# Second attention: when the products of probabilities and values are issued within a group

**Trace summary.** The page is one execution under the profiler, slowest core; times in us unless marked ns, Lnnn a source line. Parts: engine busy times, 40 slices in busy tenths (PEclk is TensorE's granted clock), DMA queues, the critical chain, the costliest instruction groups (busy, mean ns, idle before and its releaser), DMA issues. The chain is left out here.

```text
span 2776.1 us, 40683 instructions
## 1 busy us (share of the span) xinstructions
PE 2093.6 (75%) x15058; PEld 1333.4 (48%) x15066; DVE 1730.6 (62%) x4843; ACT 1029.4 (37%) x2059; POOL 378.9 (14%) x377
## 2 busy tenths in 40 slices
PE   3767667675279988888888888888888888456682
PEld 1323333232256666666666666666666665312230
DVE  6455464645657778777777787777776766541124
ACT  1433424333043443444444434444444443111112
POOL 1001010100011011111110111010011110024453
PEclk9676767767689999999999999999999999778886
DMA  4002030100311211221112222111121110579997
GB/s 139 1 31 84 1 99 1 61 1 31 120 60 47 55 53 40 79 77 39 54 31 57 68 93 70 39 50 55 37 84 54 39 31 8 213 257 302 320 271 229
DMA packets 66554, 234.90 MB, mean 85 GB/s; under 512 B 10496, under 2 KB 19840, under 8 KB 55488
## 3 DMA queue, kind: packets, MB, share of 16 engines
q1 hardware_dynamic: 40464, 163.49, 16.0%
q0 software_dynamic: 13024, 41.49, 7.4%
q10 hardware_dynamic: 12880, 27.41, 3.1%
HBM read 212.04 MB, written 42.88 MB: 92 GB/s over the span
## 5 line engine op out<-in xcount | busy, mean ns | idle before, releaser
L479 ACT ACTIVATE region<-ps 128x512 f32<-128x512 f32 (+3 forms) x408 | 238.7, 600 | 554.9 <-PE ps L919 328.0
L860 PE MATMUL ps<-heavy 128*128 128x256 f16 (+1 forms) x4096 | 367.5, 247 | 44.2 <-issue 21.9
L860 PEld LDWEIGHTS ps<-heavy 128*128 128x128 f16 x4096 | 320.8, 98 | 127.4 <-issue 54.0
L888 PE MATMUL ps<-region 128*128 128x512 f32 (+1 forms) x1024 | 342.1, 462 | 27.6 <-ACT region L584 26.0
L413 POOL TENSOR_TENSOR region<-region,mhalf 128x10 f32<-128x10 f32 (+1 forms) x80 | 149.7, 1871 | 1327.3 <-DVE region L1318 1327.3
L598 ACT ACTIVATE region<-ps,region 128x512 f32<-128x512 f32 x256 | 178.5, 697 | 256.7 <-DVE region L1375 256.2
L932 PEld LDWEIGHTS ps<-region 128*128 128x128 f32 x2048 | 254.3, 194 | 38.7 <-issue 30.4
L932 PE MATMUL ps<-region 128*128 128x128 f32 x2048 | 271.3, 279 | 0.5 <-DVE region L1396 0.4
L573 ACT ACTIVATE region<-ps,region 128x128 f32<-128x128 f32 x512 | 190.1, 473 | 76.6 <-DVE region L1346 76.6
L1375 DVE TENSOR_REDUCE region<-ps 128x1 f32<-128x512 f32 x256 | 175.4, 685 | 63.6 <-PE ps L888 63.6
L679 PE MATMUL ps<-region 32*128 32x384 f16 (+3 forms) x1536 | 143.7, 394 | 88.3 <-DVE region L1233 53.8
(11 more groups left out here) (238 smaller groups left out, 3134.7 us busy)
## 6 DMA issues: line engine op xcount, KB each, us to landing
heavy<-wbd SPq DMA_DIRECT2D x32, 1536.0 KB, 6.3
heavy<-in_w1v1T SPq DMA_DIRECT2D x32, 1536.0 KB, 10.4
heavy<-in_wprojT POOLq DMA_DIRECT2D x32, 512.0 KB, 4.9
region<-in_w2a ACTq DMA_DIRECT2D x29, 512.0 KB, 5.0
wbd<-heavy SPq DMA_DIRECT2D x8, 1536.0 KB, 9.0
region<-in_wkvxT SPq DMA_DIRECT2D x16, 512.0 KB, 3.8
region<-in_w2b ACTq DMA_DIRECT2D x29, 256.0 KB, 5.9
heavy<-in_wbT POOLq DMA_DIRECT2D x4, 1536.0 KB, 11.1
```

Source lines behind the costliest of these rows:

```text
L479: nc.scalar.activation(out, in_, ACT.Copy, scale=scale).then_inc(done, 1)
L860: last = mm(out, xq[:, f // G % 2, q, k, blk], wb[:, f % 2, part, k, c:c + w], start=(n == 0), stop=(n == 7))
L888: return mm(out, uf[:, q, blk], keys, start=True, stop=True)
```

**Old kernel.**

- time, median of 3 runs: 2786.94 us (2781.43 to 2790.04)
- the profiled execution, its own time: 2777.97 us
- its span: 2776.1 us
- TensorE busy in matmuls: 2093.6 us (75%)
- VectorE busy: 1730.6 us (62%)
- ScalarE busy: 1029.4 us (37%)
- GpSimd busy: 378.9 us (14%)

**Task.**

```python
def _gqa(q, k, v):
    scale = 1.0 / np.sqrt(q.shape[-1])
    scores = jnp.einsum('bsghd,btgd->bghst', q, k) * scale
    p = jax.nn.softmax(scores, axis=-1)
    return jnp.einsum('bghst,btgd->bsghd', p, v)
...
q = _ln(fp8_linear(ln_out, wq, ...).reshape(b, s, g, hpg, d), qln_w, qln_b)
k = _ln(fp8_linear(ln_out, wk, ...).reshape(b, s, g, d), kln_w, kln_b)
v = fp8_linear(ln_out, wv, ...).reshape(b, s, g, d)
core = _gqa(q, k, v).reshape(b, s, nh * d)
...
xout = _gqa(qx, kx, vx).reshape(b, s, nh * d)
cat = jnp.concatenate([core, xout], axis=-1)
catq = _div_clamp_fp8(cat, proj_smooth)
return jnp.einsum('bsi,oi->bso', catq, wproj) * (proj_in_scale * proj_w_scale)
```

**Patch.** TensorE issues the product of tile 2 in step 6 instead of step 7, that of tile 3 in step 7 instead of 8, that of tile 4 in step 8 instead of 9, and that of tile 5 in step 9 instead of after it. The products of tiles 6 and 7 stay where they were, on either side of the second units' turn. VectorE's `output(0)`, which needs the product of tile 3 and which the product of tile 4 waits for, moves from step 8, after `normal(7)`, to step 7, after `tile_stats` and before `normal(7)`.

```diff
@@ TensorE, group(it, front)
                     if i in (3, 4):
                         attend_x(i - 3)
-                    if i >= 5:
-                        attend(i - 5)
+                    for k in {5: (0,), 6: (1, 2), 7: (3,), 8: (4,), 9: (5,)}.get(i, ()):
+                        attend(k)
                     if front and i == 0 and shared(f):
                         context(f)
...
                         logits(b - 1)
-                attend(5)
                 if front:
                     unit(f, 0)
                 attend(6)
@@ VectorE, group(it, front)
                     if i in (3, 4):
                         output(i - 1, s["oB_ps"], it * 2 + (i - 2))
-                    if i == 8:
-                        output(0, s["oT_ps"], it * NS + J)
                     if front and i == 0 and shared(f):
                         context_normed(f)
                     if front and i in (1, 2, 6, 7):
                         tile_stats(f, (1, 2, 6, 7).index(i))
+                    if i == 7:
+                        output(0, s["oT_ps"], it * NS + J)
                     if front and i in (3, 8):
                         pair_scales(f, (3, 8).index(i))
```

**Outcome.** Slower: a run takes 1.1% more time than it did.

The changed kernel takes 2819.22 us (median of 4 runs, 2810.43 to 2823.41), the kernel before 2788.49 us beside it: a ratio of 1.0108 with a 95% interval of 1.0074 to 1.0143, slower by about 30 us. The profiled execution took 2815.8 us, its span is 2814.0 us against 2776.1 us.

The account below looks back on a forecast made before the run. The chain to the first units' turn (VectorE's statistics, GpSimd's power, ScalarE's normalisation) was taken as the bound. Delays of 16 + 5 = 21 us, lowered to plus 15 us, gave 2802 us, range 2784 to 2814.

Parts of the forecast that it names:

- TensorE waits ahead of the turn, and the product taken from there saves nothing: First units' turn: TensorE already idles 1.4 us each time for ScalarE's units, so removing a product only lengthens that.
- The second product of step 6 delays the projection, and VectorE with it, in about half of the groups: Step 6: eight more matmuls precede the last key and value projection, so VectorE starts about 0.65 us late.
- VectorE's output ahead of the last scaling costs about 0.3 us in every group: Before the last probabilities' scaling: the first output's 0.74 us cut starts ScalarE's normalisation about 0.3 us later in any case.
- The sum of the two, 21 us: Over 31 groups: about 1.0 us in about 16 and 0.3 us in 15, 16 + 5 = 21 us.
- May spare some slow stretches of its clock: Steps 8 and 9: products moved up fill TensorE's idle time, perhaps sparing slow clock; part of lowering 21 to 15 us.
- The rival forecast: Steps 7 to 9: TensorE paces most groups, one product (1.05 us) saved in half, about 2771 us; chance of faster 0.14.

**Why the prediction was wrong in size and right in direction.**

The prediction was 2802 us, slower by 0.5%, with a range up to 2814 us. The change made the kernel slower by 1.1%, to 2819.22 us: the right sign, half the size, outside the range.

**Main cause.** The kernel is slower for two reasons. The change puts off the next group's first units' turn: 13.9 us over the 31 groups in one trace of the changed kernel, 17.9 us in another. And it lengthens the pause of TensorE ahead of that turn from 1.18 to 1.89 us and opens one of 1.07 us before it; in 13 and 15 of the 31 groups the granted clock then falls to half right behind the turn, in the kernel before in one. The stretch from the turn to the next group's opening took 329.9 and 338.5 us in all instead of 306.7 us. With dummy matmuls (repeated products, their results written over) in these two pauses, and nothing else changed, no low-clock stretch began there, and the time fell from 1.0133 (1.0116 to 1.0151) to 1.0085 (1.007 to 1.01) of the kernel before. In a changed kernel whose second product of step 6 stood behind the projection, filling the pause ahead of the turn alone took the time from 1.0126 (1.008 to 1.0172) to 1.0032 (1.0015 to 1.0049).

**TensorE waits ahead of the turn, and the product taken from there saves nothing: right.** The wait for ScalarE's units grew from 1.18 to 1.89 us per group; its total from 40.3 to 58.7 us. The prediction read the wait before as 1.4 us in each of 28 groups, but one of the 28 waits is 6.9 us long and lies ahead of the first group; the others are about 1.2 us. The product of tile 4, which had stood there, moved to a place where TensorE now idles 1.07 us for VectorE's output.

**The second product of step 6 delays the projection, and VectorE with it, in about half of the groups: right.** In one group VectorE's statistics waited 0.59 us for the projection and began 0.67 us later behind the step's first product than in a like group before; forecast was 0.65 us. With that product issued behind the projection, the sum over the groups of the time from a group's opening to the next units' turn fell by 5.9 us, and the 15 groups that had come 0.8 to 0.9 us late mostly came 0.2 to 0.3 us late.

**VectorE's output ahead of the last scaling costs about 0.3 us in every group: right in size.** The last tile's copy now ends where ScalarE starts the units, with no idle time between. Ten of the other 16 groups came 0.2 to 0.3 us late, and so did most of the 15 later ones once the projection stood ahead of that product. The output was not put back by itself, so this part is read from the trace and not shown by a run.

**The sum of the two, 21 us: somewhat large.** It was 1.0 us in 16 groups and 0.3 us in 15; measured were 0.8 to 0.9 us in 15 and 0.2 to 0.3 us in ten, while five groups were 0.3 to 1.0 us shorter: 13.9 us in the sum, and 17.9 us in a second trace.

**"May spare some slow stretches of its clock": this step failed.** The prediction took 6 us off, partly because products moved up would fill idle time in steps 8 and 9 and so save low clock; no row gave the size of this term. The products moved up filled the pause ahead of the last tile's turn (0.92 us before), but opened one of 1.07 us ahead of the product of tile 4 and lengthened the one ahead of the units' turn to 1.89 us. In the 6 us about the turn of one group TensorE was busy 3.04 us, in a like group before 3.90 us, and then the clock was low. The sign of the term was wrong: filling the two pauses gave back 13 us of time, and the part behind the turn grew by 23.2 us in one trace and 31.8 us in another. The Trainium skill's page "TensorE: Matmul & The Clock Gate", in the section "A second HAM failure mode: psum-queue depth-cycling", tells of a kernel whose brief idle times between groups of matmuls were frequent enough to make the clock swing between its two levels; the trace here agrees, with 1.07 and 1.89 us of pause ahead of the fall in 13 of 31 groups.

**The rival forecast, that TensorE and not VectorE paces steps 7 to 9, so that a faster kernel of about 2771 us comes out:** it did not hold. The last tile's turn did not come earlier. In two like groups it stood 5.5 us behind the first product of step 6 before the change (1272.39 to 1277.92 us) and 6.9 us behind it after (1281.35 to 1288.23 us).

**What stays open.** In the changed kernel the pause ahead of the turn is needed for a low clock right behind it: with it filled there was none in the 31 groups of any of three kernels. It is not enough: the kernel before with this pause at 1.84 us, made by leaving out three quarters of the product of tile 5, had 3 such stretches and was not slower (0.9986, 0.9967 to 1.0004), and with one more matmul in each group as well it had 6. Nor does the busy time around the turn decide it: of 6 us TensorE was busy 3.04 us in all groups of the changed kernel, with and without a low clock behind, and 2.6 to 3.2 us in nearly all groups of the kernel with the product cut. What picks out the groups is not known. Filling only the pause ahead of the turn gave 1.0115 (1.0086 to 1.0145), filling only the other 1.0122 (1.0105 to 1.0139); neither is clear of the changed kernel in time. Moving the product behind the projection took delay off, and no gain in time shows with the pause open (1.0126, 1.008 to 1.0172), while with the pause filled it is worth 0.8% (1.0032 against 1.0115). Whether savings and clock act on each other is not settled. With both pauses filled the trace was 22.9 us longer than the one before: 20.4 us ahead of the turns, 0.1 us behind them, the rest elsewhere. Some 6 us of the 20.4 lie in two groups whose clock fell 23 us ahead of the turn; why it fell there is not known.

**What to carry to other kernels.**

Moving an engine's work from a wait to another place changes not only the chain but where that engine idles; before moving TensorE's work, list its pauses around, and count longer or more of them as a possible cost of the clock behind them; here it came in 13 and 15 of 31 groups, and in another kernel with one such pause in 3. Work taken out of a wait that another engine ends saved nothing here; it had been a useful filler. An in-order engine's queue has to be checked for what slips behind each thing moved up: one product of 0.89 us put off the projection that the chain was waiting for.

**What the runs showed of the hardware that was not expected.**

More work was not always more time: dummy matmuls in TensorE's pauses made the changed kernel 0.5% faster, and one matmul of 0.86 us added to each of 31 groups of the kernel before cost 19 us (a ratio of 1.0068, 1.0045 to 1.0092), less than its own 27 us; the granted clock of that kernel was 0.876 to 0.881 of full speed, beside it 0.868 to 0.875. Less work was not clearly less time: three quarters of one product left out of each of these groups, 20 us of matmuls, gave 0.9986 (0.9967 to 1.0004). Pauses of 1.84 to 1.89 us ahead of the turn, with TensorE at work on both sides, were followed by the low clock 3 times in 31 groups in one kernel and 15 times in another. The lengths of the matmuls in the rows agree with the granted clock on record: eight matmuls of a product take 1.06 us at full speed and 1.91 us at half.
